# Order of the inserted product and the first row score in the slots of two cross attentions

## What was changed

The call that issues the first row score of a slot moves from the start of the slot to just behind the inserted product. In slots 6 and 7, which have no inserted product, the order stays. Waits are unchanged and travel with the calls they belong to.

```diff
             def batch(i, s, first, last):
                 b = 2 * i + s
                 for t in range(PAIRS):
-                    row_scores(i, s, t, 0, first)
-
                     if t == 0 and not last:
                         if not first:
                             pe.wait_ge(ctx_dma[1 - s], 16 * (i + s))
...
                     if t == 5 and not last:
                         pe.wait_ge(v_ready, SB * b + 3)
                         place_queries(b + 1)
+                    row_scores(i, s, t, 0, first)
                     if t >= 5:
                         key_scores(b, s, t - 5, (0, 1), first)
```

## What the kernel has to compute

```python
def _L1_xattn_ref(q, k, v, Wq, bq, Wk, bk, Wv, bv, Wo, bo):
    qh = (q @ Wq.T + bq).reshape(B, Nq, H, D).transpose(0, 2, 1, 3)
    kh = (k @ Wk.T + bk).reshape(B, Nkv, H, D).transpose(0, 2, 1, 3)
    vh = (v @ Wv.T + bv).reshape(B, Nkv, H, D).transpose(0, 2, 1, 3)
    scale = D ** (-0.5)
    attn = jax.nn.softmax(jnp.einsum('bhqd,bhkd->bhqk', qh, kh) * scale, axis=-1)
    out = jnp.einsum('bhqk,bhkd->bhqd', attn, vh)
    out = out.transpose(0, 2, 1, 3).reshape(B, Nq, C)
    return out @ Wo.T + bo
...
x = x + jnp.tanh(g_xattn[0]) * _L0_xattn_ref(_layernorm(x, axis=-1), ctx_1024, ctx_1024, mask_BxSxS2_if1, ...)
x = x + jnp.tanh(g_ffn[0]) * _L0_ffn_ref(_layernorm(x, axis=-1), ...)
x = x + jnp.tanh(g_xattn[1]) * _L1_xattn_ref(_layernorm(x, axis=-1), ctx_1024, ctx_1024, ...)
x = x + jnp.tanh(g_ffn[1]) * _L1_ffn_ref(_layernorm(x, axis=-1), ...)
```

## Where the time went without the edit

| What | Value |
|---|---|
| Time, median of 3 runs | 2217.85 us (2216.8 to 2221.78) |
| Profiled execution: time, span | 2215.81 us, 2213.9 us |
| TensorE matmuls busy, whole span | 2073.4 us (94%) |
| VectorE busy, whole span | 1538.2 us (69%) |
| ScalarE busy, whole span | 1344.9 us (61%) |
| 60 to 970 us (first cross attention): TensorE, VectorE, ScalarE busy | 895.66, 652.71, 594.62 us of 910 |
| 1160 to 2070 us (mostly the second): TensorE, VectorE, ScalarE busy | 850.85, 668.17, 598.78 us of 910 |
| Granted TensorE clock in these two stretches | 1.00, 0.97 |

### Profiler output for the unedited kernel

The page is one execution under the profiler, slowest core; times in us unless marked ns, Lnnn a source line. Parts: engine busy times, 40 slices in busy tenths (PEclk is TensorE's granted clock), DMA queues, the critical chain, the costliest instruction groups (busy, mean ns, idle before and its releaser), DMA issues. The chain is left out here.

```text
span 2213.9 us, 76368 instructions
## 1 busy us (share of the span) xinstructions
PE 2073.4 (94%) x30296; PEld 1488.4 (67%) x30298; DVE 1538.2 (69%) x4505; ACT 1344.9 (61%) x2358; POOL 846.5 (38%) x734
## 2 busy tenths in 40 slices
PE   4999999999999999979989779999999999999789
PEld 2677777777777777758875357777767667777545
DVE  3777777777777777746754567777777777777455
ACT  2566666666666666632233257777767767777466
POOL 4555555555555555305542222222322223222021
PEclk7999999999999999989988899999999999999889
DMA  6655555555556555310001264455445544554200
GB/s 178 153 150 147 145 148 144 145 146 146 147 146 145 145 146 147 99 35 2 0 1 51 53 151 116 113 140 140 114 113 137 133 125 113 124 145 112 78 6 14
DMA packets 88356, 248.73 MB, mean 112 GB/s; under 512 B 17656, under 2 KB 20128, under 8 KB 87840
## 3 DMA queue, kind: packets, MB, share of 16 engines
q1 hardware_dynamic: 77696, 194.99, 36.3%
q10 hardware_dynamic: 10400, 49.72, 7.4%
HBM read 90.45 MB, written 0.92 MB: 41 GB/s over the span
## 5 line engine op out<-in xcount | busy, mean ns | idle before, releaser
L900 DVE CUSTOM_DVE_ANT_0 p_scratch<-p_row_ps,p_maskb 128x500 f32<-128x500 f32 x768 | 503.1, 674 | 215.1 <-issue 208.3
L902 DVE TENSOR_REDUCE p_mxp<-p_row_ps 128x1 f32<-128x500 f32 x768 | 496.2, 674 | 167.5 <-PE p_row_ps L599 164.8
L622 PEld LDWEIGHTS p_sT_ps<-p_qpack,p_kpack 128*128 128x128 bf16 (+1 forms) x6144 | 440.9, 100 | 219.5 <-issue 63.3
L622 PE MATMUL p_sT_ps<-p_qpack,p_kpack 128*128 128x112 bf16 (+1 forms) x6144 | 548.3, 213 | 6.3 <-ACT p_qpack L810 1.6
L599 PE MATMUL p_row_ps<-p_kpack,p_qpack 128*128 128x500 bf16 x1536 | 526.1, 380 | 24.7 <-DVE p_mxp L902 14.0
L778 ACT ACTIVATE p_pT<-p_sT_ps 128x896 f32<-128x896 f32 x512 | 468.9, 916 | 59.7 <-PE p_sT_ps L622 51.9
L505 POOL TENSOR_TENSOR p_kpart<-p_krest,p_zero 128x500 bf16<-128x500 f32 x192 | 195.6, 1019 | 613.5 <-DVE p_krest L925 613.2
L638 PE MATMUL p_pv_ps<-p_pT,p_vx 128*32 128x112 f32 (+1 forms) x12288 | 406.0, 263 | 7.2 <-issue 6.3
L638 PEld LDWEIGHTS p_pv_ps<-p_pT,p_vx 128*32 128x32 f32 (+1 forms) x12288 | 286.2, 110 | 44.4 <-issue 8.3
L618 PE MATMUL p_sT_ps<-p_pen,identb 128*128 128x448 bf16 (+2 forms) x1024 | 284.3, 306 | 2.5 <-ACT p_qpack L810 1.2
L780 ACT ACTIVATE p_pT<-p_sT_ps 128x448 f32<-128x448 f32 x512 | 278.2, 543 | 0.0
(11 more groups left out here) (255 smaller groups left out, 2366.7 us busy)
## 6 DMA issues: line engine op xcount, KB each, us to landing
p_kpack<-p_kpart SPq DMA_DIRECT2D x768, 187.5 KB, 6.1
x_ctxT<-in_ctxT ACTq DMA_DIRECT2D x60, 750.0 KB, 7.6
p_maskb<-in_mask SPq DMA_DIRECT2D x64, 328.1 KB
p_maskT<-in_maskT SPq DMA_DIRECT2D x32, 336.0 KB, 6.5
p_kpack<-p_ones SPq DMA_DIRECT2D x8, 375.0 KB, 5.2
e_w<-in_w SPq DMA_DIRECT2D x1, 2064.0 KB
e_w<-in_w SPq DMA_DIRECT2D x1, 2048.0 KB
p_qstack<-p_kpack ACTq DMA_DIRECT2D x16, 112.0 KB, 5.0
```

What stands on the lines that cost most here:

```text
L622: mm = pe.matmul(sT_ps[0:m, k, c:c + ROWS].rearrange("x (h q) -> x h q", q=T), kpack[:, s, t, j * KC:j * KC + m], qpack[:, s, t, :, 0:T], ...
L900: dve.tensor_tensor_reduce(scratch[:, turn, :], bank, maskb[:, s, k * SW:(k + 1) * SW].bitcast(F32), 1.0, -3.0e38, ALU.add, ALU.max, mxp[: ...
L902: dve.tensor_reduce(mxp[:, t, k:k + 1], bank, AX.X, ALU.max).then_inc(s_taken, 1)
```

## Forecast, written ahead of the run

TensorE was taken to bound both cross attentions. From 2217.85 us, plus 40 (slot 1), plus 6 (slot 4), minus 2 (slot 5), the forecast was 2262 us, range 2236 to 2280 us.

## Measured

New time over old: 1.0357, so slower.

The changed kernel took 2294.91 us (median of 4 runs, 2291.54 to 2308.24) against 2217.32 us of the kernel before (4 runs in all, 2213.91 to 2221.78). The ratio is 1.0357 with a 95% interval of 1.0332 to 1.0382: 3.6% slower.

The account below looks back on a forecast made before the run.

Parts of the forecast that it names:

- Slot 1, forecast as 0.65 us per batch, 40 us: Keys' product of slot 1 waits for slot 0's later rest of keys: about 0.65 us per batch, 40 us over both attentions.
- the later start of the keys' product: In slot 1, keys start about 0.35 us later, as one row product instead of two covers TensorE before them.
- The row product that now follows the keys instead of filling their wait: In slot 1, the row product of 0.21 us still follows after the keys' product.
- The keys' weight load that is no longer hidden: In slot 1, the weight load of the keys' product is no longer hidden, about 0.1 us.
- Slot 4, forecast as 6 us, as ScalarE's later work would absorb most: Slot 4 splits and turns maxima within the slot, values ahead of the row; ScalarE's later work absorbs most delay: 6 us more.
- Slot 5, forecast as 2 us gained by earlier queries: In slot 5, earlier queries gain perhaps 2 us.
- The way to a gain: VectorE's slack brings keys in time, inserted product fills 14.0 us of row-product waits: 2204 us; chance of faster 0.07.

## Afterwards

### Why the prediction was right in direction and too low

The time was forecast at 2262 us, within 2236 to 2280; it became 2294.91 us, above the range. Slower was right, the size was not: 44 us forecast, 77.6 us measured.

- **Main cause.** VectorE's first maximum of a slot comes later when the inserted product stands ahead of the first row score. In slots 0 and 4 VectorE has the splitting of the maxima behind it (the maxima of four slots are put into two bf16 parts, which TensorE then turns), and TensorE waits for what comes behind: in slot 4 for the split maxima, in slot 1 for the rest of the keys that VectorE forms in slot 0 behind the splitting, a wait that slot 1's own row product no longer fills. TensorE's wait for the split maxima rose from 3.9 to 28.2 us, that for the rest of the keys from 0.3 to 28.9 us. With the first row score put ahead again in slots 0, 1 and 4 alone, the kernel took 2226.14 us beside 2221.31 us of the kernel before, a ratio of 1.0012 (0.9995 to 1.0029), and every slot had its old length.
- **Slot 1, forecast as 0.65 us per batch, 40 us.** Right in mechanism, and near in size. Slot 1 grew by 0.73 us in the first attention and by 0.70 us in the second, and slot 0 by 0.06 us: 48 us. Of the three terms, the later start of the keys' product, forecast as 0.35 us, was 0.41 and 0.49 us (medians). The row product that now follows the keys instead of filling their wait was 0.21 us in both, as forecast. The keys' weight load that is no longer hidden, forecast as 0.1 us, fits the 0.11 us that the first attention lost besides; the second lost nothing besides. With the first row score put ahead in slot 0 alone, slot 1 was 0.54 and 0.49 us shorter than in the changed kernel; with that in slot 1 alone, 0.21 us.
- **Slot 4, forecast as 6 us, as ScalarE's later work would absorb most.** This step failed. Slot 4 grew by 0.34 and 0.51 us, and slot 5 gave back only 0.10 and 0.13 us: 19 us net. With the first row score put ahead in slot 4 alone, the kernel took 2267.61 us instead of 2294.91 us, and both slots had their old lengths. The trace of the kernel before has the numbers for it: in the second attention the turning began 0.15 us behind the end of the splitting, and it does so in the changed kernel, where TensorE waits for it. That is the hand-over and no slack, so a delay of 0.52 us made the slot 0.51 us longer. In the first attention the interval was 0.27 us, and 0.12 us of a delay of 0.47 us was absorbed.
- **Slot 5, forecast as 2 us gained by earlier queries.** There was no such gain: with slots 2, 3 and 5 alone left in the changed order, slot 5 took what it took before. Its shorter time in the changed kernel was the part of slot 4's delay that it absorbed.
- **The way to a gain, that VectorE has slack enough and the inserted product fills the 14.0 us in which row products waited for VectorE.** Those waits grew to 17.6 us. Of the 14.0 us, 12.2 us lay in slot 7, whose order did not change. VectorE had slack on average, 67% busy, but none in the chain that mattered. The Trainium skill, Perfetto Trace Analysis, Optimizing Scalar/DVE Operations, says that where ScalarE or VectorE is not saturated and yet causes bubbles on other engines, breaking up its instructions may let work finish sooner. The condition is what this trace shows; no run here tried the remedy.
- **Not in the sum.** TensorE's pauses of uneven length, for which the profile names no releaser, made 8 us of the profiled difference. Added to 48 and 19 us they give 75 of the 75.8 us.

### What to carry to other kernels

An order of independent products is not free to choose just because the engine that runs them is the bottleneck: ask which one starts the longest chain on another engine that comes back within the slot, and issue that first. Before moving it, write down for each place where the bottleneck engine meets that chain the time between the chain's end and the consumer's start, less what the hand-over takes even where the consumer waits (0.15 us from the splitting to the turning here); a delay beyond that is paid in full, slot after slot, unless a named wait behind it gets shorter. A wait hidden behind a product is a wait: moving the product away uncovers it.

### What the runs showed of the hardware that was not expected

TensorE makes pauses of up to 4.2 us for which the profile names no releaser, mostly in slots 6, 7 and 0. In the changed kernel the longest of them was this one, in the timeline, ahead of weighing the values:

```profile
1674.11 0.96 PE L638 MATMUL p_pv_ps<-p_pT,p_vx 128*32 128x112 f32 x11 [2.70 <-issue]
```

It stands in slot 7 of the same batch in all six profiled kernels, with 2.35 to 3.25 us. The DMA packets of the traces tell more. The six kernels have 62 such pauses of more than 0.6 us inside the attentions' slots, and 58 of them end 1.27 to 1.71 us after the end of a 16 KB packet of the instruction queue, though these packets come some 9 us apart. This points to the loading of TensorE's instructions; no run here tested it.

Summed over both attentions, what lies above the slots' medians ran from 13.6 to 38.3 us in the six kernels, without an order that follows the number of moved slots: 13.6 us with none, 27.3 us with three, 17.2, 29.6 and 38.3 us with five, 21.5 us with all six. Runs of one kernel lay up to 22 us apart (2283.4 to 2305.04 us with slot 1 restored), to which the pauses may add, so smaller differences were read from slots here.
